# Shared-key attention: units of two heads and 256 queries, and one stage for addition, norm, keys and values

### What is the reference?

```python
def _L1_attn_ref(x, Wq, bq, Wk, bk, Wv, bv, Wo, bo):     # H = 16, DK = DV = 64
    q = (x @ Wq + bq).reshape(B, S, H, DK)
    k = x @ Wk + bk
    v = x @ Wv + bv
    scores = jnp.einsum('bshd,btd->bhst', q, k) / np.sqrt(DK).astype(x.dtype)
    w = jax.nn.softmax(scores, axis=-1)
    out = jnp.einsum('bhst,btd->bshd', w, v).reshape(B, S, H * DV)
    return out @ Wo + bo
...
x = x + _L0_ffn_ref(_layernorm(x, axis=-1), ...)
x = x + _L1_attn_ref(_layernorm(x, axis=-1), ...)
x = x + _L1_ffn_ref(_layernorm(x, axis=-1), ...)
```

### What does the change do?

A unit becomes two heads and 256 queries, side by side in the 512 columns. The values of the two heads go to the two halves of the output bank, so a unit's output projection contracts both heads at once. The denominators come from a product with ones, already spread over the partitions; VectorE inverts them as 128x256 and scales the values ahead of the projection. The projection moves into the fourth quarter, and one of VectorE's additions moves behind the split maxima. Addition, layer norm, keys and values become one stage, pipelined in four groups of four tiles.

```diff
-def shared_attention_stage(nc, stage, ps, x, xnT, const, wq, bq, WoD, k_hl, k_uh, V):
-
-    UNITS = GROUPS * HEADS
+def shared_attention_stage(nc, stage, ps, x, xnT, const, wq, bq, WoP, k_hl, k_uh, V):
+
+    PAIRS = HEADS // 2
+    HQ = QG // 2
+    UNITS = NT // HQ * PAIRS
     QW = QG * P
+    HEAD = (slice(0, HQ * P), slice(HQ * P, QW))
     RING = NT
     ST, MX, OB, XB = 0, 2, 6, 7
     DVE_TILES = (3, 6, 9, 12, 15)
...
-        oT = [sb(f"oT{n}", [P, QW], F32) for n in range(2)]
+        oT = [sb(f"oT{n}", [P, HQ * P], F32) for n in range(2)]
+        ones = sb("ones", [P, HD], F32)
         negm = [sb(f"negm{n}", [P, QG], F32) for n in range(2)]
         m2 = [sb(f"m2{n}", [P, QG, 2], F16) for n in range(2)]
-        den, rden = sb("den", [P, QG], F32), sb("rden", [P, QG], F32)
-        den_summed = sem("den_summed")
+        rden = sb("rden", [P, HQ * P], F32)
         unit = sb("unit", [P, 1], F32)
...
-                g, h = divmod(u, HEADS)
+                g, pair = divmod(u, PAIRS)
                 wait(pe, y_added, u - 3)
                 wait(pe, q_low, u)
-                nc.tensor.matmul(ps[:, XB, :], wq[:, h].rearrange("p a e -> p (a e)"), xnT[:, g * QW:(g + 1) * QW],
-                                 start=True, stop=True).then_inc(q_made, 1)
+                for a in range(2):
+                    mm = nc.tensor.matmul(ps[:, XB, HEAD[a]], wq[:, 2 * pair + a].rearrange("p a e -> p (a e)"),
+                                          xnT[:, g * HQ * P:(g + 1) * HQ * P], start=True, stop=True)
...
                 for kt in range(4 * r, 4 * r + 4):
-                    a = kt % 2
-                    mm = nc.tensor.matmul(ps[a * HD:(a + 1) * HD, OB, :], V[:, kt, :], pT[kt % RING][:],
-                                          start=(kt < 2), stop=(kt >= NT - 2))
+                    for a in range(2):
+                        mm = nc.tensor.matmul(ps[a * HD:(a + 1) * HD, OB, HEAD[0]], V[:, kt, :], pT[kt % RING][:, HEAD[a]],
+                                              start=(kt == 0), stop=(kt == NT - 1))
...
                     pe.wait_ge(q_low, u + 4)
-                for m in range(QG):
-                    mm = nc.tensor.transpose(ps[:, XB, m * P:(m + 1) * P], acc["dve"][u % 2][:, m * P:(m + 1) * P], const["ident"][:])
+                for a in range(2):
+                    mm = nc.tensor.matmul(ps[a * HD:(a + 1) * HD, XB, HEAD[0]], ones[:], acc["dve"][u % 2][:, HEAD[a]], start=True, stop=True)
                 mm.then_inc(den_ready, 1)
 
             def output(u):
 
-                pe.wait_ge(o_out, u + 1)
-                pe.wait_ge(rden_ready, u + 1)
-                for m in range(QG):
-                    mm = nc.tensor.matmul(ps[:, XB, m * P:(m + 1) * P], oT[u % 2][:, m * P:(m + 1) * P], WoD[:, 1 + u % HEADS, :],
+                pe.wait_ge(o_scaled, u + 1)
+                for m in range(HQ):
+                    mm = nc.tensor.matmul(ps[:, XB, m * P:(m + 1) * P], oT[u % 2][:, m * P:(m + 1) * P], WoP[:, u % PAIRS, :],
                                           start=True, stop=True)
                 mm.then_inc(y_ready, 1)
 
                         values(u, r - 1)
...
                     elif r == 0 and is_unit(u - 1):
                         values(u - 1, 3)
+                    if r == 3 and is_unit(u - 1):
+                        output(u - 1)
                     if r == 3 and is_unit(u + 1):
                         turn_maximum(u + 1)
                     if is_unit(u):
...
                     if r == 1 and is_unit(u - 1):
                         denominator(u - 1)
-                    if r == 2 and is_unit(u - 1):
-                        output(u - 1)
...
-                nc.scalar.activation(oT[u % 2][:], ps[:, OB, :], ACT.Copy).then_inc(o_out, 1)
+                nc.scalar.activation(oT[u % 2][:], ps[:, OB, HEAD[0]], ACT.Copy).then_inc(o_out, 1)
...
             def invert(u):
 
                 dve.wait_ge(den_ready, u + 1)
+                wait(dve, o_scaled, u)
+                nc.vector.reciprocal(rden[:], ps[:, XB, HEAD[0]]).then_inc(rden_ready, 1)
+                dve.wait_ge(rden_ready, u + 1)
+                dve.wait_ge(o_out, u + 1)
+                nc.vector.tensor_tensor(oT[u % 2][:], oT[u % 2][:], rden[:], ALU.mult).then_inc(o_scaled, 1)
+
+            def output(u):
+
+                rows = x[:, HQ * (u // PAIRS):HQ * (u // PAIRS) + HQ, :]
+                dve.wait_ge(y_ready, u + 1)
                 wait(dve, y_added, u)
-                nc.vector.tensor_reduce(den[:], ps[:, XB, :].rearrange("p (m n) -> p m n", n=P), AX_X, ALU.add).then_inc(den_summed, 1)
-                dve.wait_ge(den_summed, u + 1)
-                nc.vector.reciprocal(rden[:], den[:]).then_inc(rden_ready, 1)
-
-            def output(u):
-
-                dve.wait_ge(y_ready, u + 1)
-                dve.wait_ge(rden_ready, u + 1)
-                for m in range(QG):
-                    t = QG * (u // HEADS) + m
-                    op = nc.vector.scalar_tensor_tensor(out=x[:, t, :], in0=ps[:, XB, m * P:(m + 1) * P], scalar=rden[:, m:m + 1],
-                                                        in1=x[:, t, :], op0=ALU.mult, op1=ALU.add)
-                op.then_inc(y_added, 1)
+                nc.vector.tensor_tensor(rows, ps[:, XB, HEAD[0]].rearrange("p (t c) -> p t c", c=C), rows, ALU.add).then_inc(y_added, 1)
...
-                    if r > 0 and is_unit(u):
-                        add(u, r - 1)
+                    if r == 1 and is_unit(u):
+                        add(u, 0)
+                    if r == 3 and is_unit(u):
+                        add(u, 1)
+                        add(u, 2)
                     if r == 3 and is_unit(u - 1):
...
-def shared_weights_stage(nc, ps, stage, x, xnT, bo, wkd, bkd, bks, wv, bv, k_hl, k_uh, V):
+def shared_weights_stage(nc, ps, stage, x, y, xnT, const, bo, wkd, bkd, bks, wv, bv, k_hl, k_uh, V):
...
+        def rows(g):
+            return slice(QG * g, QG * g + QG)
...
+            def add(g):
+                nc.vector.tensor_tensor(x[:, rows(g)], x[:, rows(g)], y[:, rows(g)], ALU.add).then_inc(x_added, 1)
+
+            def statistics(g):
+                dve.wait_ge(x_added, g + 1)
+                for t in range(QG * g, QG * g + QG):
+                    nc.vector.bn_stats(stats[:, t, :], x[:, t, :]).then_inc(stats_done, 1)
+                for t in range(QG * g, QG * g + QG):
+                    dve.wait_ge(stats_done, t + 1)
+                    nc.vector.bn_aggr(mv[:, t, :], stats[:, t, :]).then_inc(mv_done, 1)
+
+            def normed(g):
+                dve.wait_ge(rstd_done, g + 1)
+                dve.wait_ge(mv_done, QG * g + QG)
+                for t in range(QG * g, QG * g + QG):
+                    nc.vector.tensor_scalar(xn[:, t, :], x[:, t, :], mv[:, t, 0:1], rstd[:, t:t + 1], ALU.subtract, ALU.mult).then_inc(xn_done, 1)
+
+            def low(g):
+                cols = slice(g * QG * P, (g + 1) * QG * P)
+                dve.wait_ge(k_out, 3 * g + 3)
+                nc.vector.tensor_tensor(k_hl[HD:P, cols], kf[g % 2][HD:P], k_uh[HD:P, cols], ALU.subtract).then_inc(k_low, 1)
+
+            def values(n):
                 dve.wait_ge(v_ready, n + 1)
-                nc.vector.tensor_tensor(V[:, 8 * n:8 * n + 8, :], ps[:, 4 + n, :].rearrange("p (t e) -> p t e", e=HD),
+                nc.vector.tensor_tensor(V[:, 8 * n:8 * n + 8, :], ps[:, V_BANK + n, :].rearrange("p (t e) -> p t e", e=HD),
                                         bv[:].unsqueeze(1).to_broadcast([P, 8, HD]), ALU.add).then_inc(v_done, 1)
+
+            for g in range(GROUPS):
+                add(g)
+                statistics(g)
+                if g > 0:
+                    normed(g - 1)
+            normed(GROUPS - 1)
+            low(0)
+            low(1)
+            values(0)
+            low(2)
+            low(3)
+            values(1)
...
+            for g in range(GROUPS):
+                cols = rows(g)
+                pool.wait_ge(mv_done, QG * g + QG)
+                pool.tensor_tensor(veps[:, cols], mv[:, cols, 1], const["eps"][:].to_broadcast([P, QG]), ALU.add).then_inc(veps_done, 1)
+                pool.wait_ge(veps_done, g + 1)
+                pool.tensor_tensor(rstd[:, cols], veps[:, cols], const["minus_half"][:].to_broadcast([P, QG]), ALU.pow).then_inc(rstd_done, 1)
+            for g in range(GROUPS):
+                pool.wait_ge(xn_done, QG * g + QG)
+                pool.tensor_tensor(x[:, rows(g)], x[:, rows(g)], bo[:].unsqueeze(1).to_broadcast([P, QG, C]), ALU.add).then_inc(bo_added, 1)
...
+        @block.tensor
+        def _(pe):
+            def turn(g):
+                pe.wait_ge(xn_done, QG * g + QG)
+                wait(pe, xnT_out, g - 1)
+                for i in range(QG):
+                    mm = nc.tensor.transpose(ps[:, TURN_BANK + g % 2, i * P:(i + 1) * P], xn[:, QG * g + i, :], const["ident"][:])
+                mm.then_inc(turned, 1)
...
+            for g in range(GROUPS):
+                turn(g)
```

(115 more changed lines are left out.)

### What did one profiled run look like?

How to read it: one execution, slowest core, us unless ns; L and a number is a source line. 1 busy time by engine, 2 the same in 40 slices (tenths; PEclk the granted TensorE clock), 3 DMA queues, 4 the chain that set the end, 5 groups by cost and what they waited for, 6 DMA issues and landing times. The chain is left out here.

```text
span 3121.6 us, 51289 instructions
## 1 busy us (share of the span) xinstructions
PE 2814.0 (90%) x18112; PEld 1340.0 (43%) x18112; DVE 2299.7 (74%) x3127; ACT 1755.9 (56%) x3613; POOL 2076.0 (67%) x1557
## 2 busy tenths in 40 slices
PE   3889988998899868788759999999999999999899
PEld 2444544454444435545523333333333333333476
DVE  4777677766777489579567787777777777777677
ACT  3556665566656558468325555555555555555587
POOL 4788888888888767357236666666666666666442
PEclk8999999999999989899869999999999999999899
DMA  4000000000000031011000000000000000000100
GB/s 89 1 1 1 1 1 1 1 1 1 1 1 1 1 76 32 22 33 32 22 0 1 1 1 1 1 1 1 1 1 1 1 1 1 1 1 1 29 22 21
DMA packets 45826, 31.76 MB, mean 10 GB/s; under 512 B 24654, under 2 KB 38528, under 8 KB 45568
## 3 DMA queue, kind: packets, MB, share of 16 engines
q1 hardware_dynamic: 45568, 28.43, 4.0%
HBM read 17.94 MB, written 1.05 MB: 6 GB/s over the span
## 5 line engine op out<-in xcount | busy, mean ns | idle before, releaser
L1616 POOL TENSOR_TENSOR at_acc_pool<-at_acc_pool,at_pT 128x512 f32<-128x512 f32 x576 | 769.2, 1335 | 384.5 <-ACT at_pT L1489 365.2
L1489 ACT ACTIVATE at_pT<-ps 128x512 f32<-128x512 f32 x1024 | 555.9, 595 | 449.2 <-PE ps L1407 449.2
L627 POOL TENSOR_TENSOR at_acc<-at_acc,at_pT 128x512 f32<-128x512 f32 (+3 forms) x512 | 625.7, 1222 | 144.2 <-ACT at_pT L400 87.4
L1521 DVE TENSOR_REDUCE at_negm<-ps 128x1 f32<-128x2048 f32 x256 | 586.6, 2291 | 138.8 <-PE ps L1388 134.6
L1416 PE MATMUL ps<-at_pT,V 128*64 128x512 f32 x2048 | 495.9, 605 | 0.7 <-ACT at_pT L1489 0.7
L400 ACT ACTIVATE at_pT<-ps 128x512 f32<-128x512 f32 (+3 forms) x640 | 307.3, 533 | 248.1 <-PE ps L241 176.1
L499 DVE TENSOR_REDUCE at_negm<-ps 128x1 f32<-128x128 f32 (+15 forms) x256 | 325.3, 1281 | 106.5 <-PE ps L276 106.4
L1406 PE MATMUL ps<-at_q_hh,k_hl 128*128 128x512 f16 x1024 | 392.3, 383 | 0.6 <-ACT at_pT L1489 0.6
L1407 PE MATMUL ps<-at_q_ml,k_uh 128*128 128x512 f16 x1024 | 389.1, 380 | 0.0
L259 PE MATMUL ps<-at_pT,at_V 128*64 128x512 f32 (+3 forms) x1280 | 284.9, 548 | 0.6 <-ACT at_pT L400 0.6
L274 PE MATMUL ps<-at_k_hh,at_q_hl 128*128 128x512 f16 (+3 forms) x640 | 161.1, 350 | 83.3 <-DVE at_negm L499 82.2
(11 more groups left out here) (252 smaller groups left out, 5648.1 us busy)
## 6 DMA issues: line engine op xcount, KB each, us to landing
loc_vs<-loc_v SPq DMA_DIRECT2D x64, 128.0 KB, 2.3
moe_w<-L_ffn_w SPq DMA_DIRECT2D x16, 256.0 KB, 3.1
loc_wqkv<-L_ffn_wqkv SPq DMA_DIRECT2D x3, 768.0 KB
wo<-L_attn_wo SPq DMA_DIRECT2D x2, 512.0 KB
wq<-L_attn_Wq SPq DMA_DIRECT2D x2, 512.0 KB, 9.0
WoD<-L_attn_Wo SPq DMA_DIRECT2D x2, 512.0 KB, 6.3
out<-x SPq DMA_DIRECT2D x4, 256.0 KB, 2.3
loc_h<-xf SPq DMA_DIRECT2D x8, 127.0 KB
```

What stands on the lines that cost most here:

```text
L627: pool.tensor_tensor(mine[:, cols], first[:, cols], pT[(s + kt) % RING][:, cols], ALU.add).then_inc(added, 1)
L1489: nc.scalar.activation(pT[kt % RING][:], ps[:, ST + kt % 2, :], ACT.Exp).then_inc(probs_ready, 1)
L1521: nc.vector.tensor_reduce(negm[u % 2][:, m:m + 1], ps[:, MX:MX + 4, :].rearrange("p b n -> p (b n)"), AX_X, ALU.max, negate=True).then_inc ...
L1616: pool.tensor_tensor(mine[:], first[:], pT[b][:], ALU.add).then_inc(added["pool"], 1)
```

### How fast was the old version?

| what | us |
|---|---|
| median of three runs (3116.61 to 3124.87) | 3116.86 |
| the profiled execution: its own time | 3123.32 |
| the profiled execution: span | 3121.6 |
| TensorE busy in the steady stretch 1700 to 2750 | 1050.00 of 1050.00 |
| VectorE busy in that stretch | 829.29 |
| ScalarE busy in that stretch | 538.80 |
| GpSimd busy in that stretch | 695.66 |
| one row maximum on VectorE (128x2048) | 2.291 |

### Faster or slower?

New time over old: 0.9934, so faster.

The changed kernel took 3097.03 us, the median of four runs (3095.39 to 3103.69), beside 3118.59 us for the kernel before in four runs: a ratio of 0.9934, with a 95% interval of 0.992 to 0.9948. The profiled execution took 3103.69 us, with a span of 3101.8 us. The prediction was 3091 us, between 3070 and 3109.

A forecast was written before the change was run, and what follows sets the result against it. TensorE was taken to bound the shared attention: 3117 - 22 (units) + 10 (waits for VectorE) - 14 (merged stage) = 3091 us, 8 in 10 between 3070 and 3109.

The forecast's parts named there:

- The prediction's first step: Shared attention: TensorE is busy throughout the steady stretch, so a unit's time is the sum of its slots; still 64 units.
- A unit was to shed 0.35 us of TensorE: Shared attention: net TensorE time saved in each unit, roughly 0.35 us, 22 us in all.
- The output projection was to go from 0.99 to 0.55 us: TensorE in each unit: four passes of 128 columns instead of eight, 0.44 us less.
- The denominators were to stay level: TensorE in each unit: queries and denominators were to take about the same time as before.
- The values, twice as many matmuls of half the length: TensorE in each quarter: sixteen passes of 256 columns for eight of 512, 0 to 0.05 us more for extra loads.
- VectorE's long reciprocal: VectorE between third and fourth maximum: 256 elements a row at 8 ns each, about 2.2 us, an estimate.
- 10 us given back: Shared attention: TensorE waits for the split maximum 0 to 0.4 us a unit, say 0.15, costing 10 us.
- the late start: VectorE in each unit: reciprocal and multiplication make the fourth maximum start some 0.6 us later.
- The way to the other side: Shared attention: GpSimd's additions delay the split maximum 0.8 us a unit, costing 51 us, ending at 3132 us; slower 0.08.
- The merged stage was to save 14 us: Ahead of the attention: addition, norm, keys and values in one pipeline instead of three stages of 33 us, 14 us off.
- The tail: End of the merged stage: some 4 us following about 16 us of VectorE work.

### Why the prediction held, and where its terms were off

The kernel became 21.6 us faster (3118.59 to 3097.03 us), and the main cause is TensorE's time in the shared attention: a unit of it went from 20.095 to 19.891 us on average, 12.4 us over the 61 units from the third to the last queries, while the merged stage ahead of it gave 9. With the two-head units alone the kernel took 3105.12 us beside 3116.13, with the merged stage alone 3108.09.

- The prediction's first step was that TensorE bounds the attention and that its slots add up. Right: it was busy for 1050.00 of 1050.00 us of the steady stretch before and after, the changes of its slots add up to the unit's 0.19 us, and when the output projection was issued twice, which adds four passes of 128 columns and nothing else, a unit grew by the 0.44 us of those passes.
- A unit was to shed 0.35 us of TensorE, 22 us in all. The mechanism was right and the size too large: 0.19 us in the steady units. The output projection was to go from 0.99 to 0.55 us and went to 0.64. Its four passes are worth 0.45 us, but at the new place, between the values and the turning of the maxima, eight passes of the same size take 1.09 us where they took 0.99 behind the scores for a maximum. The denominators were to stay level and grew from 0.49 to 0.58 us as a product with ones. The values, twice as many matmuls of half the length, cost 0.01 us more a quarter, as predicted (0 to 0.05).
- VectorE's long reciprocal was to start the fourth maximum 0.6 us late, so that TensorE would wait 0.15 us a unit for the split of the maxima: 10 us given back. Wrong: nothing was given back. The step that failed is the late start. The reciprocal's 256 elements were priced at 8 ns each, drawn from rows of 8 and 16 elements, which made 2.2 us; it took 1.75. So the multiplication behind it ended 0.1 us ahead of the scores for the fourth maximum (2207.00 beside 2207.11), and the split maximum was ready 0.68 us before TensorE came to turn it. The reciprocal's size is not the whole of the error: 0.45 us more would have started the fourth maximum 0.3 us late and left about that much of the 0.68 us, an estimate from these times. So a wait was not due even at the predicted size; the 0.6 and the 0.15 us were put too high too, and the prediction does not add them up from its terms.
- The way to the other side was a split that comes 0.8 us late in each unit, because GpSimd's additions stretch the reciprocal or the multiplication. They did not: the median is 1.748 us for the one and 0.424 for the other, and one multiplication of 64, at 1.124, was longer by more than a few hundredths. But a late split was a real danger, and the moved addition is what keeps it off. With that one addition put back ahead of the fourth maximum the split came late in each unit, TensorE waited 0.90 us for it, and the kernel took 3156.33 us beside 3116.13 for the kernel before: without that move the change would have been a loss of 1.3%. The prediction counted the move in, but gave it no price.
- The merged stage was to save 14 us: 16 us of work on VectorE and a tail of 4 in place of 33. It saved 9 and takes 24.4 us. The tail is the term that was too small: VectorE's last norm ended 16.1 us after the stage's start, and 8.25 us followed, not 4. In that time ScalarE, with three instructions of 0.67 us for each group of keys, works without a break to 1592.70, 2.4 us before the end of the stage, and VectorE's last steps wait for it. The estimate had also left out that the last group's norm takes 3.99 us instead of 1.08 while GpSimd adds the bias, but the timeline records no wait of TensorE's for it. When one of ScalarE's three instructions was given to VectorE, the stage stayed at 24.8 us, because TensorE then waited for VectorE. So the cause of the long tail is read from a timeline and not shown by a run.

That the total came out well is in part luck. The prediction's errors had opposite signs: 14 us too much saved (9 in the units, 5 in the stage), and 10 us of a wait that did not come. The total of 3091 us was nearer than its terms. The 1.7 us more after the last queries are not the change's doing: the attention's end grew by 0.1 us, and the rest came in the expert stage, whose code is the same and which took 206.8 us in the profiled executions of the kernel before and of five other variants, and 208.4 in those of the changed kernel and of a sixth.

### What carries over to other kernels?

Where one engine is never idle, price a change by that engine's slots, read from start to start, and price the place of an instruction too: eight passes of one size cost 0.10 us more at another place among the other matmuls. Then look at how long ahead of that engine the results of the others are ready: here 0.68 us decided between 0.7% faster and, with one addition of another engine moved back, 1.3% slower. Taking work off an engine that is not the bottleneck can make a kernel slower, if its instructions then meet those of a neighbour.

### What did the hardware show that was not expected?

A VectorE instruction of 128x4 elements can wait out a whole GpSimd addition of 128x512. With the reciprocal replaced by a copy, the second half of the split took 1.27 us instead of 0.17 in 27 of 64 units, and ended 0.02 us after GpSimd's addition; its mean was 635 ns, beside 166 in the changed kernel. In each of the 27 the addition had started 5 to 12 ns ahead; where it started 4 ns ahead or later, nothing was held. The Trainium skill, on the page "SBUF — State Buffer", section "Who interferes with whom", says that VectorE and GpSimd share a pair of ports, taken for a whole instruction at a time, so that the later one is held up entirely, and that a VectorE instruction with two inputs in SBUF contends with a GpSimd instruction that reads SBUF. These traces agree: both inputs of the split lie in SBUF, and it is held for the addition's length, not slowed in proportion. The maximum, which reads one input from PSUM, took 2.29 us throughout.

The reciprocal's cost at 256 elements a row could not be drawn from small sizes: 189 ns for 8 elements and 253 for 16 make 8 ns an element, but 256 took 1748, which is (1748 - 253) / 240 = 6.2 ns for each further element. The small ones read SBUF and the large one PSUM, so the length need not be the only cause.
